# Attention with pair bias: the bias copied into the PSUM banks by ScalarE and VectorE, scores accumulated on top

## The edit

For all units but the first, the products of the bias with the identity are gone. ScalarE copies `bias_qk` into bank 0 and VectorE copies it into bank 1, each as soon as the row maxima of the unit before have been read from that bank; the rough scores are accumulated on top. ScalarE also copies `bias_kq` into banks 2 and 3 once the exponentials of the unit before have read them both; the products with minus the identity and the exact scores are accumulated on top, half by half, with a signal after each half. VectorE's addition to `probsT` is gone, and the exponentials read the banks. Before the loop, TensorE opens banks 2 and 3 with one product of 128 columns each. GpSimd's wait for a free bias buffer names the new readers.

```diff
--- before.py
+++ after.py
@@ -289,6 +289,7 @@
 
 
 class SmallAttention:
+
 
 
 
@@ -358,7 +359,9 @@
         if mask:
             self.pair_loaded = [sig(f"pair_loaded{i}", 16) for i in range(2)]
             self.pair_biased = sig("pair_bias")
-            self.biased = sig("scores_with_pair_bias")
+            self.opened, self.half_maxed, self.half_shifted = sig("banks_opened"), sig("row_maxima_of_half"), sig("half_less_max")
+            self.low_biased, self.high_biased = sig("bank_0_with_bias"), sig("bank_1_with_bias")
+            self.exp_biased = sig("exp_banks_with_bias")
         self.order_projections()
 
     def projections(self, g):
@@ -433,13 +436,16 @@
         if b % self.group == 0:
             t.wait_ge(*(self.q_rough.at(self.count_of[g, "q", m] - KD) if g else self.q_first.at(m + 1)))
             t.wait_ge(*self.keeper((g, "k", m)))
-        if self.mask and m == 0:
-            t.wait_ge(*self.pair_biased.at(b + 1))
-        c.take(0, 1)
-        if self.mask:
+        if self.mask and u:
+            t.wait_ge(*self.low_biased.at(u))
+            t.wait_ge(*self.high_biased.at(u))
+        else:
+            c.take(0, 1)
+        if self.mask and u == 0:
+            t.wait_ge(*self.pair_biased.at(1))
             for j in range(2):
                 t.matmul(c.banks[j].rearrange("p (h k) -> p h k", h=4), c.identb,
-                         self.r_q[b % 2][:, None, :].to_broadcast([P, 4, P]), start=True, stop=False, skip_group_check=True)
+                         self.r_q[0][:, None, :].to_broadcast([P, 4, P]), start=True, stop=False, skip_group_check=True)
         for i in range(4):
             for j in range(2):
                 r = slice(64 * j, 64 * j + 64)
@@ -447,6 +453,32 @@
                               start=not self.mask and i == 0, stop=True, skip_group_check=True)
         mm.then_inc(*self.scored.up())
         c.freed[0] = c.freed[1] = self.maxed.at(u + 1)
+
+    def pe_open(self):
+
+        c, t = self.c, self.c.nc.tensor
+        c.take(2, 3)
+        t.wait_ge(*self.keeper((0, "k", 0)))
+        for j in range(2):
+            mm = t.matmul(c.banks[2 + j], c.identb, self.kb[0][:, 0, :], start=True, stop=True)
+        mm.then_inc(*self.opened.up())
+
+    def pe_scores_for_exp_on_bias(self, u):
+
+        c, t = self.c, self.c.nc.tensor
+        b, m = u // 2, u % 2
+        g, ts = b // self.group, slice(b % self.group * P, (b % self.group + 1) * P)
+        t.wait_ge(*self.maxed.at(u + 1))
+        for j in range(2):
+            r = slice(64 * j, 64 * j + 64)
+            t.wait_ge(*self.exp_biased.at(2 * u + j + 1))
+            for i in range(4):
+                t.matmul(c.banks[2 + j][:, i * P:(i + 1) * P], self.maxes[u % 2][:, j, i:i + 1].to_broadcast([P, P]), c.neg_ident,
+                         start=False, stop=False, skip_group_check=True)
+            mm = t.matmul(c.banks[2 + j].rearrange("p (h q) -> p h q", h=4), self.kT[g][r, m, ts], self.q4[g % 2][r, m, :, ts],
+                          start=False, stop=True, skip_group_check=True)
+            mm.then_inc(*(self.shifted if j else self.half_shifted).up())
+        c.freed[2] = c.freed[3] = self.exped.at(u + 1)
 
     def pe_scores_for_exp(self, u):
 
@@ -464,7 +496,7 @@
             mm = t.matmul(c.banks[2 + j].rearrange("p (h q) -> p h q", h=4), self.kT[g][r, m, ts], self.q4[g % 2][r, m, :, ts],
                           start=False, stop=True, skip_group_check=True)
         mm.then_inc(*self.shifted.up())
-        c.freed[2] = c.freed[3] = self.biased.at(2 * u + 2) if self.mask else self.exped.at(u + 1)
+        c.freed[2] = c.freed[3] = self.exped.at(u + 1)
 
     def pe_times_v(self, u):
 
@@ -515,6 +547,8 @@
                 for k in range(self.group + 3):
                     self.tail.tail_pe(k, 0, self.group)
             self.pe_project(x)
+        if self.mask:
+            self.pe_open()
         for u in range(units + 8):
             if u >= 7 and u % 2 == 1 and u // 2 - 3 < B:
                 c.ln_turn(self.s + 1, u // 2 - 3)
@@ -523,7 +557,7 @@
             if u < units:
                 self.pe_scores_for_max(u)
             if self.mask and 1 <= u <= units:
-                self.pe_scores_for_exp(u - 1)
+                self.pe_scores_for_exp_on_bias(u - 1)
             if 2 <= u <= units + 1:
                 self.pe_times_v(u - 2)
             if not self.mask and 1 <= u <= units:
@@ -558,16 +592,44 @@
 
     def act_exp(self, u):
         c, a = self.c, self.c.nc.scalar
-        if not self.mask:
-            a.wait_ge(*self.shifted.at(u + 1))
-            if u >= 2:
-                a.wait_ge(*self.weighed.at(u - 1))
+        a.wait_ge(*self.shifted.at(u + 1))
+        if u >= 2:
+            a.wait_ge(*self.weighed.at(u - 1))
         for j in range(2):
-            probs = self.probs[u % 2][:, j].rearrange("p h q -> p (h q)")
-            if self.mask:
-                a.wait_ge(*self.biased.at(2 * u + j + 1))
-            a.activation(probs, probs if self.mask else c.banks[2 + j],
+            a.activation(self.probs[u % 2][:, j].rearrange("p h q -> p (h q)"), c.banks[2 + j],
                          ACT.Exp, scale=self.scale).then_inc(*(self.exped if j else c.astep).up())
+
+    def act_bias_for_max(self, u):
+
+        c, a, b = self.c, self.c.nc.scalar, u // 2
+        a.wait_ge(*self.half_maxed.at(u))
+        a.wait_ge(*self.pair_biased.at(b + 1))
+        a.activation(c.banks[0].rearrange("p (h k) -> p h k", h=4), self.r_q[b % 2][:, None, :].to_broadcast([P, 4, P]),
+                     ACT.Copy).then_inc(*self.low_biased.up())
+
+    def act_bias_for_exp(self, u, j):
+        c, a, b = self.c, self.c.nc.scalar, u // 2
+        a.activation(c.banks[2 + j].rearrange("p (h q) -> p h q", h=4), self.r_k[b % 2][:, None, :].to_broadcast([P, 4, P]),
+                     ACT.Copy).then_inc(*self.exp_biased.up())
+
+    def act_exp_and_biases(self, u):
+
+        c, a, units = self.c, self.c.nc.scalar, 2 * B
+        if u >= 2:
+            a.wait_ge(*self.weighed.at(u - 1))
+        read = []
+        for j in range(2):
+            a.wait_ge(*(self.shifted if j else self.half_shifted).at(u + 1))
+            a.activation(self.probs[u % 2][:, j].rearrange("p h q -> p (h q)"), c.banks[2 + j],
+                         ACT.Exp, scale=self.scale).then_inc(*(self.exped if j else c.astep).up())
+            read.append((self.exped if j else c.astep).now())
+            if j == 0 and u + 2 < units:
+                self.act_bias_for_max(u + 2)
+        if u + 1 < units:
+            a.wait_ge(*self.pair_biased.at((u + 1) // 2 + 1))
+            for j in range(2):
+                a.wait_ge(*read[j])
+                self.act_bias_for_exp(u + 1, j)
 
     def late_act(self):
         if self.late:
@@ -588,12 +650,21 @@
                 for k in range(self.group + 3):
                     self.tail.tail_act(k, 0, self.group)
             self.act_project(x)
+        if self.mask:
+            c.nc.scalar.wait_ge(*self.opened.at(1))
+            c.nc.scalar.wait_ge(*self.pair_biased.at(1))
+            for j in range(2):
+                self.act_bias_for_exp(0, j)
         for u in range(units + 8):
             if u >= 7 and u % 2 == 1 and u // 2 - 3 < B:
                 c.ln_keep(self.s + 1, u // 2 - 3)
             for k in self.tail_steps(u):
                 self.tail.tail_act(k, self.group, B)
-            if 1 <= u <= units:
+            if self.mask and u == 0:
+                self.act_bias_for_max(1)
+            if self.mask and 1 <= u <= units:
+                self.act_exp_and_biases(u - 1)
+            if not self.mask and 1 <= u <= units:
                 self.act_exp(u - 1)
             for x in self.behind[u]:
                 self.act_project(x)
@@ -625,17 +696,15 @@
             v.wait_ge(*self.shifted.at(u - 1))
         for j in range(2):
             v.tensor_reduce(self.maxes[u % 2][:, j, :], c.banks[j].rearrange("p (h k) -> p h k", h=4),
-                            AX.X, ALU.max).then_inc(*(self.maxed if j else c.vstep).up())
-
-    def dve_bias(self, u):
+                            AX.X, ALU.max).then_inc(*(self.maxed if j else self.half_maxed if self.mask else c.vstep).up())
+
+    def dve_bias_for_max(self, u):
 
         c, v, b = self.c, self.c.nc.vector, u // 2
-        v.wait_ge(*self.shifted.at(u + 1))
-        if u >= 2:
-            v.wait_ge(*self.weighed.at(u - 1))
-        for j in range(2):
-            v.tensor_tensor(self.probs[u % 2][:, j], c.banks[2 + j].rearrange("p (h q) -> p h q", h=4),
-                            self.r_k[b % 2][:, None, :].to_broadcast([P, 4, P]), ALU.add).then_inc(*self.biased.up())
+        v.wait_ge(*self.pair_biased.at(b + 1))
+        v.wait_ge(*self.maxed.at(u))
+        v.tensor_copy(c.banks[1].rearrange("p (h k) -> p h k", h=4),
+                      self.r_q[b % 2][:, None, :].to_broadcast([P, 4, P])).then_inc(*self.high_biased.up())
 
     def dve_normalize(self, b):
         c, v = self.c, self.c.nc.vector
```

(8 more changed lines are left out.)

## What the kernel has to compute

```python
def _L1_xattn_ref(query, key, value, relative_time, attn_mask, Wq, bq, Wk, bk, Wv, bv, Wout, bout):
    ...
    scale = HEAD_DIM ** (-0.5)
    scores = jnp.einsum('bhqd,bhkd->bhqk', Q, K)
    scores = (scores + relative_time) * scale
    scores = jnp.where(attn_mask[:, None, :, :], scores, -jnp.inf)
    attn = jax.nn.softmax(scores, axis=-1)
    attn = jnp.nan_to_num(attn, nan=0.0)
    out = jnp.einsum('bhqk,bhkd->bhqd', attn, V)
    out = out.transpose(0, 2, 1, 3).reshape(Bsz, Slen, HIDDEN)
    return out @ Wout.T + bout
```

## The kernel as it stood

| | |
|---|---|
| time, median of 3 runs | 2187.66 us (2186.94 to 2188.73) |
| profiled execution | 2185.82 us, span of its profile 2184.6 us |
| busy, whole span | PE 92%, PEld 69%, DVE 55%, ACT 34%, POOL 26% |
| chain that ended last | PE 81%, DVE 9%, ACT 4%, issue 3%, POOL 2% |
| mean granted TensorE clock | 0.965 |
| attention with the bias | about 470 to 640 us of the span |
| attention of the third block, without a bias | about 1003 to 1155 us |

### Its profile

The page is one execution under the profiler, slowest core; times in us unless marked ns, Lnnn a source line. Parts: engine busy times, 40 slices in busy tenths (PEclk is TensorE's granted clock), DMA queues, the critical chain, the costliest instruction groups (busy, mean ns, idle before and its releaser), DMA issues.

```text
span 2184.6 us, 39079 instructions
## 1 busy us (share of the span) xinstructions
PE 2018.1 (92%) x15561; PEld 1506.7 (69%) x15561; DVE 1194.3 (55%) x2693; ACT 745.4 (34%) x1487; POOL 568.1 (26%) x758
## 2 busy tenths in 40 slices
PE   7998799978999999997998999979999999999798
PEld 3555688844569999983554566758867777676687
DVE  4665122259974222227776777567724545456687
ACT  4442111134321111123444444222234343332674
POOL 2321200056534100016433655400000000000376
PEclk9998899999989999997999999999999999999799
DMA  3002677611106399951101211773200000000000
GB/s 102 2 2 99 255 290 287 235 49 35 39 9 224 134 331 334 331 172 52 59 12 54 82 77 63 266 305 110 85 1 1 1 1 1 1 11 11 1 18 23
DMA packets 64183, 227.37 MB, mean 104 GB/s; under 512 B 13826, under 2 KB 38914, under 8 KB 49027
## 3 DMA queue, kind: packets, MB, share of 16 engines
q1 hardware_dynamic: 59396, 212.29, 27.1%
q0 software_dynamic: 4608, 12.59, 1.8%
HBM read 183.43 MB, written 41.42 MB: 103 GB/s over the span
## 4 chain that ended last, share of the span: by engine, by line
PE 81%; DVE 9%; ACT 4%; issue 3%; POOL 2%; DMA 1%; SPq 0%; DVEq 0%; POOLq 0%; ACTq 0%
PE bank L1288 15%; PE bank L1302 7%; PE bank L917 6%; PE bank L1890 5%; PE bank L1831 5%; PE bank L1778 4%; PE bank L464 4%; PE bank L487 4%; PE bank L138 3%; PE bank L424 3%; PE bank L975 3%; PE bank L910 3%; PE bank L985 3%; PE bank L2324 2%; PE bank L460 2%
## 5 line engine op out<-in xcount | busy, mean ns | idle before, releaser
L1288 PE MATMUL bank<-block_T,expert_w 128*128 128x128 f32 (+1 forms) x2352 | 279.8, 277 | 1.6 <-issue 1.6
L1288 PEld LDWEIGHTS bank<-block_T,expert_w 128*128 128x128 f32 (+1 forms) x2352 | 271.2, 189 | 14.0 <-issue 9.3
L1492 DVE TENSOR_TENSOR hidden<-silu,bank 128x256 f32<-128x256 f32 x202 | 78.6, 390 | 283.4 <-ACT silu L1379 283.4
L155 POOL TENSOR_SCALAR ln_var_eps<-ln_mean_var 128x1 f32<-128x1 f32 x128 | 30.9, 241 | 778.8 <-DVE ln_mean_var L150 778.4
L1379 ACT ACTIVATE silu<-bank 128x256 f32<-128x256 f32 x202 | 72.5, 359 | 403.4 <-PE bank L1288 402.0
L1302 PE MATMUL bank<-expert_w,hidden 128*128 128x256 f32 (+1 forms) x588 | 141.6, 383 | 0.0
L627 DVE TENSOR_REDUCE row_max<-bank 128x4 bf16<-128x512 f32 x192 | 122.7, 680 | 10.4 <-PE bank L446 10.0
L1831 PE MATMUL bank<-x_normed,dispatch 128*128 128x256 f32 x512 | 117.4, 384 | 6.5 <-POOL dispatch L2086 6.5
L749 POOL MEMSET values_of_two_heads<- 128x1024 f32 x4 | 3.7, 947 | 454.1 <-PE bank L1302 454.1
L569 ACT ACTIVATE probsT<-bank 128x512 f32<-128x512 f32 x128 | 69.5, 594 | 150.6 <-PE bank L464 149.8
L1089 DVE RECIPROCAL recips<-bank 128x512 f32<-128x512 f32 x32 | 107.5, 3358 | 20.9 <-PE bank L975 20.9
(11 more groups left out here) (298 smaller groups left out, 4199.6 us busy)
## 6 DMA issues: line engine op xcount, KB each, us to landing
expert_w<-in_L_experts SPq DMA_DIRECT2D x39, 1536.0 KB, 9.0
expert_w<-in_L_experts SPq DMA_DIRECT2D x23, 2176.0 KB, 9.0
combine_exp_rows<-slot_logits SPq DMA_DIRECT2D x16, 1024.0 KB, 3.9
expert_w<-in_expert_w SPq DMA_DIRECT2D x11, 1024.0 KB, 7.8
dispatch<-combine_exp_rows SPq DMA_DIRECT2D x10, 1024.0 KB, 5.5
block_rows<-sorted_x SPq DMA_DIRECT2D x62, 128.0 KB, 8.7
sorted_y<-block_out SPq DMA_DIRECT2D x62, 128.0 KB, 8.9
slot_logits<-combine_exp_rows SPq DMA_DIRECT2D x6, 1024.0 KB, 4.7
```

What stands on the lines that cost most here:

```text
L1288: mm = t.matmul(c.banks[o][0:m, at:at + P], w[:, col:col + m], x_in[:, k, :], start=k == 0, stop=k == KD - 1)
L1492: v.tensor_tensor(self.hid[s % 2][0:m, gr[0]:gr[0] + len(gr), :], self.silu[number % 2][0:m, 0:size].rearrange("p (c t) -> p c t", t=P), c ...
```

## On the chip

Run time went up by 0.92%.

The changed kernel takes 2206.86 us (median, 2206.3 to 2208.79) against 2187.3 us for the kernel before in the same rounds: ratio 1.0092, 95% interval 1.008 to 1.0104. It is slower by 19.6 us.

What follows compares the result with a forecast made beforehand. The prediction took TensorE and VectorE as near their limit in the attention with bias, 5.1 us a unit. TensorE's 18 us less 8 us for order gave 10 us: 2178 us, range 2169 to 2190.

Steps and rivals of the forecast that it cites:

- the sum for TensorE: Attention with bias: TensorE loses 62 of 64 bias products of 379 ns, about 0.6 us per unit, some 18 us.
- under 4.6 us a unit: Attention with bias: after the change none of TensorE, VectorE and ScalarE is over a unit of 4.6 us.
- 22 had been forecast: VectorE loses two additions of 681 ns per unit, gets one copy of 0.65 us: 0.7 us less per unit, 22 us.
- as priced: ScalarE gets three copies at 594 to 630 ns, 1.8 us per unit, going from 2.1 to about 3.9 us.
- The feared way of ending slower: Each unit a ScalarE round trip (3.0 us), two handovers and TensorE's half product, exceeding 5.2 us: 2195 us; slower 0.15.
- The 8 us for the new order: Attention with bias: 8 us taken off for refills after both exponentials, query-making on ScalarE and the earlier-needed pair bias.
- the late pair bias: GpSimd's pair bias is wanted half a unit earlier, by ScalarE and VectorE, whose queues it blocks; part of 8 us.
- 10 had been forecast: Net gain of the whole kernel: 18 less 8 is 10 us; faster by over 0.2% with chance 0.68.

## Looking back

### Why the prediction was wrong

**Main cause.** TensorE was nearly full in the attention with bias (busy for 69.3 of 71.6 us in the second 16 of its 32 units), and the change gave it more work, not less. It issues, for each unit, the product with minus the identity and the exact scores of one half before those of the other. In the kernel before the two exact-score products, each on 64 partitions, one on 0 to 63 and one on 64 to 127, were neighbours and ran at the same time: 1.13 us for both. After the change they take 1.12 us each. That and the extra changes between kinds of products cost 1.16 us in each of 32 units, 37 us. The bias products that went were worth 0.52 us a unit from start to start, 16 us (19.4 us of busy time). That leaves 21 us, and from its first rough scores to its last the attention took 183.3 us in place of 162.5, 20.8 us more. With the two products put back side by side and every copy, wait and signal kept, the kernel took 2183.1 us in place of 2206.9; with nothing but the split put into the kernel before, that took 2220.8 us in place of 2187.7. These two show the cause from both sides.

**Is it the concurrency?** With both products of the kernel before on the same 64 rows, order and waits unchanged, the pair took 1.98 us in place of 1.13 and the kernel 2207.7 us (one run). So 0.85 us of the 1.15 us of the split is lost overlap of the row halves; the other 0.30 us comes with a second change between 128-row bf16 and 64-row f32 products and back. Two pages of the Trainium skill name both parts. "TensorE: Matmul & The Clock Gate" (Part 3, Packing small matmuls, The mechanism) says that products on different row groups of the array run at the same time; here two did, in 1.13 us against 1.98 us on the same rows, and the overlap was lost as soon as 128-row products stood between them. "TensorEngine Tiling (Array Packing)" (Key Properties) says that a change of the tiling mode drains TensorE; the 0.30 us agree with it, but the runs do not part the drain from the change of data type.

**The step that failed** is the sum for TensorE. The prediction took the 62 bias products off (18 us; the trace shows 19.4 us busy, 16 us from start to start) and put nothing on for the new order of the products that stay, which cost 37 us. "Half by half" in the change entered it only as handovers and waits. It had TensorE under 4.6 us a unit; in the changed kernel TensorE is busy for 171.4 us from the first rough scores to the last, 5.4 us a unit. The overlap could be read in the trace of the kernel before: 64-row products of 641 ns each, 64 of them in the second half of the attention, add up to 41 us, and the group was busy for only 18.1 us. Of four records that together take 1.13 us, two must run beside the other two.

**The steps that held.** VectorE: the additions were busy for 41.0 us over the whole attention, the copies in their place for 21.5 us, so 19.5 us less, where 22 had been forecast; a copy took 695 ns, and 0.65 us had been put down. ScalarE: copies of 594 and 602 ns, as priced. Neither was the limit of the changed kernel: in its second 16 units TensorE is busy for 79.5 of 79.5 us. TensorE's busy time (us), its granted clock, the DMA share and GB/s in the first and the second 16 units, the kernel before and then the kernel after:

```profile
470.00:561.10 91.10, 75.38 (x866) 0.93 0.16 46
561.10:632.70 71.60, 69.28 (x889) 1.00 0.06 16
```

```profile
470.60:574.40 103.80, 91.91 (x831) 0.85 0.15 42
574.40:653.90 79.50, 79.50 (x863) 1.00 0.05 12
```

The second 16 units are at the full 2.4 GHz in both kernels (clock 1.00) and still 7.9 us longer, so the clock is not the cause. In the first 16 the granted clock is 0.85 against 0.93 and they are 12.7 us longer; some of these 12.7 us may be the clock's. How much was not measured, but the order of the products acts there too at nearly the same clock: with the two products side by side again and all copies kept, the first 16 units had a granted clock of 0.87 and took 92.4 us, 11.4 us less than in the changed kernel.

**The feared way of ending slower** was another one: a round trip through ScalarE's queue. With two of ScalarE's three copies cut from 594 to 273 ns in the changed kernel, it took 2206.9 us, the same as without the cut. The direction of that risk came true, its mechanism did not.

**The 8 us for the new order.** The prediction took 8 us off its 18 because the banks under the exponentials are refilled only after both exponentials and because ScalarE's copies of the queries and the late pair bias hold the refill up. With the split taken out, the change as the prediction had it in mind took 2183.1 us, 4.6 us less than before, where 10 had been forecast. So the deduction was too small, by some 5 us. The waits that it named are there: in that kernel TensorE waits 7.1 us for the refills, and refill, exponentials and copies of the queries make up about a fifth of the chain in the second 16 units. With the refill also cut short, the attention from its first rough scores to its last took 158.7 us in place of 163.1, but the kernel only 0.4 us less, 2182.7 us. In its trace the chain then runs through a ring of VectorE and TensorE: normalize, maxima, the copy into bank 1, rough scores, exact scores, values, 8.24 us for two units, with the new copy (0.71 us) inside. That ring is read from the chain of waits and was not tried by a run of its own, and why the 4.4 us did not reach the end stays open.

### What to carry to other kernels

Before a change inserts anything between two products of 64 rows each, look whether they run in different row halves: if the busy time of the group is well below count times the mean length of one, they do, and splitting the pair costs that overlap: here 2.24 us in place of 1.13. A product removed from a nearly full TensorE need not be worth its busy time even if the order of the others stays: here 4.6 us of 16 to 19 us reached the end, and TensorE waited instead (25.9 of 163.1 us idle in the attention, 18.0 of 162.5 before). Work added to it, or an overlap lost, costs most of its time: of the 37 us of the split 33 us reached the end of the kernel before. Signals after each half can be had without giving up the pair: put the preparation of both halves first and the two products last, as in the kernel that took 2183.1 us.

### What the runs showed of the hardware

Two f32 products of 64 rows and 512 columns take 1.13 us side by side on different row halves and 1.98 us one behind the other on the same rows; with four bf16 products of 128 rows between them 2.24 us by themselves, and the whole stretch with the eight products 2.76 us against 1.61. A copy of 128x512 bf16 from SBUF into a PSUM bank took 602 ns on ScalarE and 695 ns on VectorE, of 128x512 f32 594 ns and of 128x128 f32 273 ns on ScalarE. In the changed kernel the products accumulate on what ScalarE or VectorE wrote into a bank that a product had opened once; for banks 2 and 3 these opening products have 512 columns each (380 ns), and not 128 as the description of the change has it.
